# Two batches' scalar-product sums and scatters taken together at the odd batch

## The edit

`prod` gets four buffers in place of two, `prod_s` and `sum_s` hold two batches. The sum over the scalar products and its product with `sh` are left out at the even batch and done for both batches, in one instruction each, at the odd one. Both batches' scatters stand in TensorE's program at the odd batch, after its half of the pick. The last pair and the general path work batch by batch as before.

```diff
-        prod_s = sb("prod_s", [P, TILES, MUL, MUL])
-        sum_s = sb("sum_s", [P, TILES, MUL])
-        prod = [sb(f"prod{s}", [P, TILES, BLOCKS, TERMS, MUL]) for s in range(2)]
+        prod_s = sb("prod_s", [P, 2, TILES, MUL, MUL])
+        sum_s = sb("sum_s", [P, 2 * TILES, MUL])
+        prod = sb("prod", [P, 4, TILES, BLOCKS, TERMS, MUL])
...
                         pick_part(i, u, first, last)
                         if slow:
                             scatter_slow(i, u, tiles(u, last))
-                        else:
-                            scatter(i, u, tiles(u, last), tiles(u + 1 - u % 2, last))
+                        elif u % 2 == 1:
+                            scatter(i, u - 1, tiles(u - 1, last), tiles(u, last))
+                            scatter(i, u, tiles(u, last), tiles(u, last))
...
             def key_distances(k, s):
 
                 act.wait_ge(keys_found, k)
+                at_least(act, distant_masks_built, k - 1)
...
-                at_least(dve, scattered, g - 1)
+                at_least(dve, scattered, g - 3)
...
+                if paired and u % 2 == 0:
+                    return node
+                if paired:
+                    k, sums_of, terms = 2 * TILES, prod_s[:, :, :, :, :].rearrange("p b t o i -> p (b t) o i"), \
+                        prod[:, u % 4 - 1:u % 4 + 1].rearrange("p b t c i o -> p (b t) c i o")
+                    sh3 = sh_slot[u // LOAD][:, u % LOAD - 1:u % LOAD + 1].rearrange("p b t c -> p (b t) c")
+                else:
+                    k, sums_of, terms, sh3 = n, prod_s[:, u % 2, 0:n, :, :], p, shv
                 dve.wait_ge(prod_s_done, g + 1)
-                dve.tensor_reduce(sum_s[:, 0:n, :], prod_s[:, 0:n, :, :], AX_X, ALU.add).then_inc(sum_s_done, 1)
+                dve.tensor_reduce(sum_s[:, 0:k, :], sums_of, AX_X, ALU.add).then_inc(sum_s_done, 1 + paired)
 
                 dve.wait_ge(sum_s_done, g + 1)
-                dve.tensor_tensor(p[:, :, 0:3, MUL, :],
-                                  sum_s[:, 0:n, :].unsqueeze(2).broadcast_to([P, n, 3, MUL]),
-                                  shv[:, :, 1:4].unsqueeze(3).broadcast_to([P, n, 3, MUL]),
-                                  ALU.mult).then_inc(msg_ready, 1)
+                dve.tensor_tensor(terms[:, :, 0:3, MUL, :],
+                                  sum_s[:, 0:k, :].unsqueeze(2).broadcast_to([P, k, 3, MUL]),
+                                  sh3[:, :, 1:4].unsqueeze(3).broadcast_to([P, k, 3, MUL]),
+                                  ALU.mult).then_inc(msg_ready, 1 + paired)
```

More of the change, by code:

```diff
@@ L449, in scatter @@
                 v = u // 2 % 2
-                hot, terms, mark = onehot[v], prod[u % 2], u % 2 * ODD_AT
+                hot, terms, mark = onehot[v], prod[:, u % 4], u % 2 * ODD_AT
                 pe.wait_ge(onehot_ready, UNROLL * i + u + 1)
@@ L693, in _ @@
             dve.memset(eps_col[:, :], EPS).then_inc(zeroed, 1)
-            for s in range(2):
-                dve.memset(prod[s][:, :, 3:BLOCKS, MUL, :], 0.0).then_inc(zeroed, 1)
+            for s in range(4):
+                dve.memset(prod[:, s, :, 3:BLOCKS, MUL, :], 0.0).then_inc(zeroed, 1)
             dve.memset(acc[:, 0:nodes_pad // 2], 0.0).then_inc(acc_zeroed, 1)
@@ L753, in _, with messages @@
                 op0=ALU.mult, op1=ALU.add).then_inc(fold_weights, 1)
-            def messages(i, u, n, last, first_of, between):
+            def messages(i, u, n, last, first_of, paired, between):
                 g = UNROLL * i + u
                 shv = sh_slot[u // LOAD][:, u % LOAD, 0:n, :]
-                r, y, w, p = (a[:, 0:n] for a in (rows[:, u], inputs[:, u % 2], w_ps[u % 2], prod[u % 2]))
-                at_least(dve, msg_ready, g)
+                r, y, w, p = (a[:, 0:n] for a in (rows[:, u], inputs[:, u % 2], w_ps[u % 2], prod[:, u % 4]))
+                if not paired or u % 2 == 0:
+                    at_least(dve, msg_ready, g)
                 if first_of > 0:
@@ L779, in messages @@
                 dve.wait_ge(w_ready, g + 1)
-                dve.tensor_tensor(prod_s[:, 0:n, :, :],
+                dve.tensor_tensor(prod_s[:, u % 2, 0:n, :, :],
                                   w[:, :, W011:W_ALL].rearrange("p t (o i) -> p t o i", o=MUL),
@@ L914, in sum_edges @@
                 dve.tensor_reduce(edge_sum[:, 0:n, :].rearrange("p t (b o) -> p (t b) o", o=MUL),
-                                  prod[u % 2][:, 0:n, :, :, :].rearrange("p t b i o -> p (t b) o i"), AX_X,
+                                  prod[:, u % 4, 0:n, :, :, :].rearrange("p t b i o -> p (t b) o i"), AX_X,
                                   ALU.add).then_inc(edges_summed, 1)
@@ L947, in step @@
                         first_of = 1 if is_last_pair(u, last) else 2 if u % 2 == 0 else 0
-                        node = messages(i, u, tiles(u, last), last, first_of, between)
+                        node = messages(i, u, tiles(u, last), last, first_of, not slow and first_of != 1, between)
                         if slow:
```

## The computation

```python
h = relu(edge_feat @ W1 + b1)
w_000, w_011, w_101, w_110 = (h @ W2 + b2).reshape(e, 4, 8, 8)   # one 8x8 matrix each per edge
s_e, v_e = s[src], v[src]                                        # 8 scalars, 8 vectors of 3
m0 = ALPHA * (einsum('ei,eio->eo', s_e * sh0, w_000) + C110 * einsum('eim,em,eio->eo', v_e, sh1, w_110))
m1 = ALPHA * (einsum('ei,em,eio->eom', s_e, sh1, w_011) + einsum('eim,eio->eom', v_e * sh0, w_101))
out = segment_sum([m0, m1], dst) + own products of the node
x = layernorm(x + out)
```

## Baseline

| | before |
|---|---|
| median of the timed runs | 3492.29 us |
| profiled execution, its own time | 3489.1 us |
| span of its profile | 3487.3 us |
| TensorE matmuls busy | 3327.8 us (95%) |
| VectorE busy | 3111.4 us (89%) |
| ScalarE busy | 2711.8 us (78%) |
| GpSimd: 2737 gathers | 2595.2 us busy, 840.9 us idle between them |
| mean granted TensorE clock | 0.997 |

### One profiled run, no edit

One profiled execution on the slowest core, in us unless ns is written; L12 is line 12 of the kernel. 1 busy time (PEld: TensorE's weight loads), 2 busy tenths in 40 slices (PEclk: granted clock), 3 DMA queues, 4 the chain that ended last, 5 costly groups with the idle time before them and its releaser, 6 DMA issues.

```text
span 3487.3 us, 94837 instructions
## 1 busy us (share of the span) xinstructions
PE 3327.8 (95%) x24279; PEld 2055.1 (59%) x24279; DVE 3111.4 (89%) x7095; ACT 2711.8 (78%) x9783; POOL 2595.4 (74%) x2741
## 2 busy tenths in 40 slices
PE   5999999999999999999999999999999999999998
PEld 3566566656566665656666656565666555666664
DVE  7889899989888888888888888898889998989897
ACT  5777777777777777777777777777777777777776
POOL 7777777777777777777777777777777777777773
PEclk9999999999999999999999999999999999999999
DMA  4111111111111111111111111111111111111111
GB/s 117 35 34 34 34 34 34 34 34 34 34 34 34 34 34 34 34 33 34 34 34 34 34 34 34 34 34 34 34 34 34 34 34 34 34 34 34 34 34 37
DMA packets 205847, 126.76 MB, mean 36 GB/s; under 512 B 107551, under 2 KB 180324, under 8 KB 205412
## 3 DMA queue, kind: packets, MB, share of 16 engines
q0 software_dynamic: 87584, 45.02, 9.2%
q1 hardware_dynamic: 118244, 81.52, 9.2%
HBM read 124.72 MB, written 1.60 MB: 36 GB/s over the span
## 4 chain that ended last, share of the span: by engine, by line
DVE 47%; issue 24%; PE 22%; DVEq 6%; DMA 0%; SPq 0%; ACT 0%; ACTq 0%
PE pick_ps L473 18%; DVE prod L792 12%; DVE prod L802 7%; DVE win_sum L892 6%; DVE prod_s L780 6%; PE win_ps L491 4%; DVE sum_s L809 4%; DVE inputs L787 3%; DVE v_sh L775 3%; DVE key_row L832 2%; DVEq L898 1%; DVEq L90 1%; DVE rows L855 1%; DVE picked_terms L846 1%; DVEq L846 1%
## 5 line engine op out<-in xcount | busy, mean ns | idle before, releaser
L411 POOL DMA_INDIRECT rows<-x_rows_dram,src_slot x2737 | 2595.2, 948 | 840.9 <-issue 800.1
L588 ACT ACTIVATE inputs<-rows,sh_slot 128x32 f32<-128x32 f32 x3125 | 743.5, 310 | 560.8 <-DVE rows L855 559.7
L473 PE MATMUL pick_ps<-x_high,masks 128*128 128x384 f32 (+1 forms) x3104 | 1144.9, 369 | 0.0
L473 PE MATMUL pick_ps<-x_low,masks 128*128 128x384 f32 (+1 forms) x3104 | 1056.5, 340 | 0.0
L444 PE MATMUL w_ps<-w_sb,hidden 64*128 64x256 f32 x6250 | 804.9, 377 | 0.3 <-ACT hidden L576 0.3
L792 DVE TENSOR_TENSOR prod<-w_ps,inputs 128x768 f32<-128x768 f32 (+1 forms) x782 | 740.1, 946 | 0.0
L596 ACT ACTIVATE dist<-cst,dst_sb 128x32 f32<-128x32 f32 x3125 | 738.6, 309 | 0.4 <-issue 0.4
L473 PEld LDWEIGHTS pick_ps<-x_high,masks 128*128 128x128 f32 x3104 | 581.7, 187 | 185.4 <-issue 128.9
L457 PE MATMUL win_ps<-prod,onehot 128*32 128x360 f32 x6250 | 636.1, 478 | 16.2 <-DVE prod L812 14.9
L444 PEld LDWEIGHTS w_ps<-w_sb,hidden 64*128 64x128 f32 x6250 | 603.4, 189 | 61.1 <-ACT hidden L576 0.8
L473 PEld LDWEIGHTS pick_ps<-x_low,masks 128*128 128x128 f32 x3104 | 584.9, 188 | 2.1
(11 more groups left out here) (67 smaller groups left out, 2176.3 us busy)
## 6 DMA issues: line engine op xcount, KB each, us to landing
feat_slot<-feat_dram SPq DMA_DIRECT2D x196, 256.0 KB
rows<-x_rows_dram,src_slot POOLq DMA_INDIRECT x2737, 2.4
node_slot<-pick_keys_dram SPq DMA_DIRECT2D x195, 64.0 KB
sh_slot<-sh_dram SPq DMA_DIRECT2D x196, 32.0 KB
src_slot<-src_dram SPq DMA_DIRECT2D x196, 8.0 KB
y_sb<-x_table_dram SPq DMA_DIRECT2D x1, 1664.0 KB, 11.6
dst_sb<-dst_dram SPq DMA_DIRECT2D x1, 1568.0 KB, 6.4
first_sb<-dst_first_dram SPq DMA_DIRECT2D x1, 1568.0 KB, 10.5
```

Source lines behind the costliest of these rows:

```text
L411: pool.indirect_dma_start(out=rows[:, u, t, :], out_offset=None, in_=x_rows, in_offset=bass.IndirectOffsetOnAxis(ap=src_slot[u // LOAD][:, ...
L473: mm = pe.matmul(pick_ps[:, 0:some * ROW], masks[s][:, low, :], table[:, low, 0:some, :].rearrange("p h c -> p (h c)"), start=low == 0 and ...
L588: op = act.activation(inputs[:, u % 2, t, 0:ROW], rows[:, u, t, :], ACT.Copy, scale=sh_slot[u // LOAD][:, u % LOAD, t, 0:1])
```

## Timing with the edit

The edit cost 5.9% of the run time.

The changed kernel takes 3698.92 us (median of 4 runs, 3698.04 to 3700.99) against 3492.26 us before in the same session (3491.04 to 3493.34): 206.7 us more, a ratio of 1.0593 with a 95% interval of 1.0574 to 1.0611. The profiled execution has a span of 3696.2 us, the mean granted TensorE clock is 0.996 as against 0.997.

The account below looks back on a forecast made before the run. A ring through VectorE and TensorE was taken to bound the kernel: 3.37 + 0.05 + 0.75 + 3.01 + 2.10 = 9.28 us a pair. Over 390 pairs, 0.53 us more each is 207 us; with a little for the branch, 3704 us, range 3650 to 3750.

Parts of the forecast that it names:

- the even batch's saving: VectorE at the even batch: dropping a sum and a product, 0.41 + 0.26 us, only adds idle time before the pick's multiply.
- The growth of the odd batch: VectorE at the odd batch: the sum grows by 0.27 us and the product by 0.10, both lying in the ring.
- TensorE's hole ahead of the joint scatters: TensorE, without the even scatter as filling, reaches the scatters at 2.6 us and idles some 0.8 us for the odd product.
- The new ring over the scatters: From the pick's multiply over odd product, both scatters and turn to the next multiply: 9.28 us a pair.
- the third: Part of the pair's time on TensorE: 0.75 us for the added scatter, 3.01 from the other scatter's start to the turn.
- 0.17 us off for the wait at the turn: TensorE before the window's turn: the old wait of 0.17 us was subtracted to get 3.01 us from scatter to turn.
- VectorE's old ring: VectorE's multiply-to-multiply loop through TensorE's turn and pick: 8.66 + 0.37 us, claimed shorter than the new ring and hidden in it.
- "A little" for the loop's branch: At the loop's branch: a small unspecified addition to the 207 us of added time.
- the late scatters the worse part of the change: On TensorE: both scatters now wait for the odd product, called worse than VectorE's growth, leaving some 0.8 us idle.

## Afterwards

### Why the prediction was right on the time, and where it failed

The forecast was 3704 us and slower; measured was 3698.9 against 3492.3 before. The main cause of the loss is that the odd batch's sum and product, now over two batches, are longer in a place that both rings of the loop pass, while what was saved at the even batch lay ahead of a wait. One ring is VectorE's own work from the multiply of the pick to the window's sum, which releases TensorE's turn of the window and so the next half of the pick; the other goes from the odd product over TensorE's two scatters, weights and hidden layer to the same turn. With these two instructions lengthened alone, in the kernel before with its scatters where they were, it took 3636.9 us (one run) against 3492.0: 144.9 of the 206.7 us.

- That the even batch's saving turns into idle time: it did. The multiply of the pick waited 1.27 and 1.36 us in two pairs after, where it had waited 0.76, and 515.0 us in all where it was 273.2.
- The growth of the odd batch, forecast as 0.27 us for the sum and 0.10 for the product: 675 less 407 is 268 ns, 359 less 258 is 101 ns. From the multiply's start to the product's end it went from 3.00 to 3.44 us, 0.07 more than the forecast's 3.37. This is a gap between sum and product: 0.10 us from the end of one to the start of the other, where it was 0.03.
- TensorE's hole ahead of the joint scatters, forecast as some 0.8 us: 0.84.
- The new ring over the scatters, forecast as 9.28 us, was over-sized. It measured 3.44 to the product's end, 0.10 to the first scatter (forecast 0.05), 3.46 from there to the turn and 2.10 to the next multiply: 9.10 us. The term that was too large is the third, forecast as 0.75 + 3.01 = 3.76 us. The two scatters took 1.35 us and not 1.50. And the forecast took 0.17 us off for the wait at the turn in the kernel before, but the trace models the ends of matmuls, and that idle time is less than what the wait cost: from the hidden layer's start to the turn's it was 1.26 us before, and 0.93 us after, where no wait of the matmuls is shown.
- The step that failed is that VectorE's old ring, put at 8.66 + 0.37 us, is shorter than the new one and hides in it. It does not hide. It is 9.10 us (the forecast left out the gap of 0.07 us), as long as the scatter ring within the loop body, and longer in the pair over the branch, where TensorE's matmuls stood still for the window's sum, 0.18 us in a pair of 9.58 and 0.41 us in one of 9.80. With the next weights moved ahead of the scatters, which fills TensorE's hole, the kernel still took 3690.3 us and the pair within the body 9.10. With the window's sum moved ahead on VectorE instead, it took 3641.9 us and the pair within the body still 9.07 in the mean. Only with both moves did it fall, to 3501.1 us against 3492.8 before.
- "A little" for the loop's branch was too little: over the run the branching pair went from 9.00 to 9.65 us in the mean and the one after it from 8.67 to 9.25. That the time came out near the forecast is luck: two misses cancel. The scatter ring was put 0.18 us too long in every pair, and the mean of the four pairs of a loop body, 9.12, 9.13, 9.65 and 9.25, is 9.29 all the same.
- The forecast called the late scatters the worse part of the change. By themselves they cost nothing: with late scatters and four buffers, but the sums batch by batch, the kernel took 3490.8 us (ratio 0.9997, 0.9988 to 1.0007). The ring over them comes only with the joint product, which the even scatter must then wait for too: with VectorE's stretch relieved it still held the kernel at 3641.9 us.

The rest, 62.0 us (3698.9 less 3636.9), comes only with joint sums. Set beside the trace of the kernel with the long instructions alone, three things make it up, by an estimate from both traces. The gap of 0.10 us between sum and product was 0.03 there: 0.07 us in each of 388 pairs, some 27 us. From the window's sum to the next multiply it is 2.81 us in the branching pair and 2.74 in the one after it, where it was 2.67: some 20 us over 97 loop bodies. And one instruction on VectorE, the cut of the next keys, took 0.42 us and not 0.18 in 77 of 388 pairs, there in 9: some 16 us. In the branching pair of 9.80 us against 9.37 all three fall together. Why the gap, the longer way after the window's sum and the longer instruction come, no trace shows: they stay open.

### What to carry to other kernels

Joining two instructions saved 0.14 and 0.16 us here, but it moves work to the later place: ask first which of the two places lies behind a wait. The saving ahead of the wait was worth nothing here, and the growth behind it, 0.44 us, came back whole in the pair (8.66 to 9.10 us). When two rings are nearly as long, shorten both, not only the one that the chain of waits names: one move here was worth 57 us, the other 9, and both 198.

### What the runs showed that was not expected

The cut of the next keys, one 128 x 128 int16 operation on VectorE, took 0.18 to 0.25 us everywhere in the kernel before. In the changed kernel it took 0.41 to 0.43 us in 77 of 388 pairs, 35 of them over the loop's branch and 30 right after it; with the weights moved ahead this was so in 67, with the window's sum moved ahead in 4, and with both moves in 1. The chain of waits can mislead, too: in the changed kernel 62% of it is TensorE's work, and it names only one of the two rings; with that ring relieved the pairs within the body stayed at 9.10 us.
